# Mixture-of-experts tower: the experts' rows added to the output by accumulating scatters

**Profile.** One profiled execution on the slowest core, in us unless ns is written; L12 is line 12 of the kernel. 1 busy time (PEld: TensorE's weight loads), 2 busy tenths in 40 slices (PEclk: granted clock), 3 DMA queues, 4 the chain that ended last, 5 costly groups with the idle time before them and its releaser, 6 DMA issues. The chain is left out here.

```text
span 1380.0 us, 35920 instructions
## 1 busy us (share of the span) xinstructions
PE 1136.7 (82%) x11313; PEld 921.5 (67%) x11314; DVE 896.9 (65%) x2708; ACT 816.0 (59%) x1674; POOL 859.5 (62%) x1077
## 2 busy tenths in 40 slices
PE   0999999998799999999999998517998899889400
PEld 0678888886567777777777776415777777777400
DVE  1789888985579998999999888611222232223187
ACT  1777777775578777777877776203344443344265
POOL 6888888753327888887888887753353443444333
PEclk9999999999999999999999999658999999999855
DMA  6888888860101111111111111113534554445299
GB/s 206 263 261 259 266 265 271 253 212 1 70 33 58 66 56 54 55 46 46 45 59 54 41 40 41 39 35 105 173 102 160 184 168 140 160 127 191 79 361 323
DMA packets 112343, 185.25 MB, mean 134 GB/s; under 512 B 17181, under 2 KB 80192, under 8 KB 110128
## 3 DMA queue, kind: packets, MB, share of 16 engines
q1 hardware_dynamic: 87952, 134.48, 28.7%
q0 software_dynamic: 24224, 48.72, 11.8%
HBM read 91.73 MB, written 87.62 MB: 130 GB/s over the span
## 5 line engine op out<-in xcount | busy, mean ns | idle before, releaser
L647 POOL DMA_INDIRECT slots<-b_rows,b_sidx x256 | 255.0, 996 | 75.9 <-issue 74.7
L1384 POOL DMA_INDIRECT back<-c_yl,c_dl x97 | 94.3, 973 | 155.3 <-DVE c_yl L1344 131.4
L984 DVE TENSOR_REDUCE b_mxp<-b_s 128x16 f32<-128x2048 f32 x64 | 146.7, 2292 | 55.7 <-PE b_s L686 55.6
L220 POOL DMA_INDIRECT a_emb<-in_table,a_ids x128 | 144.6, 1129 | 41.5 <-issue 35.3
L1310 ACT ACTIVATE c_ht<-c_ph,c_b 128x128 f32<-128x128 f32 x256 | 73.0, 368 | 160.7 <-PE c_ph L1266 160.7
L858 ACT ACTIVATE b_et<-b_s 128x2048 f32<-128x2048 f32 x64 | 120.2, 1878 | 32.7 <-PE b_s L701 30.5
L1302 ACT ACTIVATE c_htl<-c_ph,c_b 128x384 f32<-128x384 f32 (+3 forms) x132 | 73.6, 574 | 55.2 <-PE c_ph L1240 53.1
L1240 PE MATMUL c_ph<-c_xtl,w 128*128 128x384 f32 (+3 forms) x264 | 91.5, 498 | 14.2 <-DVE c_xtl L1335 13.5
L1384 POOL DMA_INDIRECT back<-c_y,c_d x64 | 62.1, 971 | 59.0 <-DVE c_y L1360 47.6
L701 PE MATMUL b_s<-b_qa,b_kp 32*128 32x128 f32 x2048 | 75.1, 283 | 15.2 <-DVE b_mxp L984 15.0
L1266 PE MATMUL c_ph<-c_xt,w 128*128 128x128 f32 x512 | 73.0, 287 | 14.3 <-issue 9.0
(11 more groups left out here) (169 smaller groups left out, 3142.8 us busy)
## 6 DMA issues: line engine op xcount, KB each, us to landing
w<-in_w SPq DMA_DIRECT2D x64, 576.0 KB
slots<-a_zrow SPq DMA_DIRECT2D x64, 528.0 KB, 5.2
back<-b_zeros SPq DMA_DIRECT2D x16, 1024.0 KB, 4.2
d_got<-back SPq DMA_DIRECT2D x32, 512.0 KB, 5.8
out<-d_res POOLq DMA_DIRECT2D x32, 256.0 KB, 5.4
a_prev<-a_emb SPq DMA_DIRECT2D x32, 224.0 KB
a_next<-a_emb SPq DMA_DIRECT2D x32, 224.0 KB
c_x<-slots SPq DMA_DIRECT2D x64, 66.0 KB
```

Of the source, the lines that this page charges most:

```text
L220: nc.gpsimd.indirect_dma_start(emb[e % AHEAD][:, t, :], None, ins["table"], bass.IndirectOffsetOnAxis(ap=ids[:, e * G + t:e * G + t + 1], ...
L647: nc_g.indirect_dma_start(ins["slots"], bass.IndirectOffsetOnAxis(ap=sidx[:, 2 * (z * G + t) + kk:2 * (z * G + t) + kk + 1], axis=0), rows ...
L984: V.tensor_reduce(mxp[:, 16:16 + 4 * P].rearrange("p (k r z) -> p r k z", k=4, z=32)[:, :, :, 0], p_s[:].rearrange("p (r k j) -> p r k j", ...
L1384: nc.gpsimd.indirect_dma_start(ins["back"], bass.IndirectOffsetOnAxis(ap=index, axis=0), rows, None, bounds_check=2 * TOKENS - 1, oob_is_e ...
```

**Starting point.**

| | before |
|---|---|
| median of three executions | 1384.2 us (1381.03 to 1385.22) |
| profiled execution: its time, its span | 1381.74 us, 1380.0 us |
| granted TensorE clock, mean | 0.941 |
| PE busy | 1136.7 us (82%) |
| DVE, ACT, POOL busy | 896.9, 816.0, 859.5 us |
| front part (to the first expert's scatter) | 0 to 945 us |
| experts (`phase3`) | 945 to 1304 us |
| combining (`phase4`) | 1304 to 1380 us |

**Reference program.**

```
h = embedding_conv(x)                           # 128 sequences of 128 tokens, 128 wide, f32
h = h + attention_with_gates(layernorm(h))
y = layernorm(h)
x = y + softmax_attention(layernorm(y))         # 8 heads; the residual that stays
x2 = layernorm(x).reshape(T, 128)               # T = 16384 tokens
gate_v, gate_i = top_k(softmax(x2 @ wr), 2)     # 64 experts, two for each token
gate_v = gate_v / sum(gate_v)
pos = place of the token in its expert's list;  keep = pos < C    # C = 1024
buf[expert, pos] = x2 * keep
out_rows = gelu(buf @ w1 + b1) @ w2 + b2        # for each expert, 128 -> 512 -> 128
h = h + x + sum over the two choices of out_rows[expert, pos] * gate * keep
```

**Modification.**

`phase4`, `back` and its clearing go. The front part stores the residual `h` to the output, group by group, followed by 1,024 spare rows. It puts the gate of a token's first choice into its row in `slots`, as 0.5 - 0.5 tanh(gap / 2). Empty slots get the number of a spare row. In `phase3` VectorE forms the gate, adds the bias as before and then multiplies each tile by its gate; GpSimd scatters the tile into the output with an added `compute_op=ALU.add`. After the scatter of an expert's first tile GpSimd waits until this one and the expert's later tiles have landed, and only then issues the next expert's.

```diff
@@ front part, SyncE @@
-                with sp.Fori(0, BACK_PARTS) as part:
-                    sp.wait_ge(wo_ps, (part + 1) * (GROUPS // BACK_PARTS))
-                    sp.dma_start(ins["back_parts"][bass.ds(part * P, P)], zeros[:]).then_inc(zeroed, 16)
-                sp.wait_ge(zeroed, 16 * BACK_PARTS)
+                with sp.Fori(0, GROUPS) as part:
+                    sp.wait_ge(sum_done, part + 1)
+                    sp.dma_start(ins["acc_seqs"][:, bass.ds(part * G, G)], s.h[:, bass.ds(part * G, G), :]).then_inc(stored, 16)
+                sp.dma_start(ins["acc_seqs"][:, SEQS:SEQS + SPARE], s.h[:, 0:SPARE, :]).then_inc(stored, 16)
+                sp.wait_ge(stored, 16 * GROUPS + 16)
@@ front part, ScalarE, once a group @@
                         nc.scalar.copy(rows[d7][:, :, CHOICE], ixf[:, :, 0]).then_inc(choice_done, 1)
+                        act.wait_ge(gap_done, o + 1)
+                        nc.scalar.activation(bent[:], gap[:, o * G:(o + 1) * G], ACT.Tanh, scale=0.5).then_inc(bent_done, 1)
+                        act.wait_ge(bent_done, o + 1)
+                        nc.scalar.activation(rows[d7][:, :, GATE], bent[:], ACT.Copy, bias=0.5, scale=-0.5).then_inc(gate_done, 1)
@@ phase3, VectorE, later tiles @@
+                            dve.wait_ge(yl_done, until)
+                            dve.reg_add(until, gates_done, 2 * j + 2)
+                            dve.wait_ge(gl_done, until)
+                            for t in range(first, first + n):
+                                last = nc.vector.tensor_scalar(yl[b1_][:, t, :], yl[b1_][:, t, :], gl[b1_][:, t:t + 1], None,
+                                                               ALU.mult)
+                            last.then_inc(outl_done, 1)
@@ phase3, VectorE, first tile @@
+                        dve.wait_ge(y0_done, e2 + 1)
+                        dve.wait_ge(g0_done, 2 * e2 + 2)
+                        nc.vector.tensor_scalar(mine, mine, g0[:, bass.ds(e2, 1)], None, ALU.mult).then_inc(out0_done, 1)
@@ phase3, GpSimd @@
                     def send(index, rows, done):
                         nc.gpsimd.indirect_dma_start(
-                            ins["back"], bass.IndirectOffsetOnAxis(ap=index, axis=0),
-                            rows, None, bounds_check=2 * TOKENS - 1, oob_is_err=False).then_inc(done, 16)
+                            ins["acc"], bass.IndirectOffsetOnAxis(ap=index, axis=0),
+                            rows, None, bounds_check=TOKENS + SPARE * P - 1, oob_is_err=True,
+                            compute_op=ALU.add).then_inc(done, 16)
...
                     if on(2):
-                        pool.wait_ge(y0_done, e2 + 1)
+                        pool.wait_ge(out0_done, e2 + 1)
                         settle(pool, s)
                         send(d0[:, e2:e2 + 1], y0[:, e2, :], sent0)
+
+                        pool.wait_ge(sent0, 16 * e2 + 16)
+                        pool.wait_ge(moved[b2_], issued[b2_])
                     if on(1):
                         by_count(pool, count, later)
@@ build @@
-        phase4(nc, s, ins, out.rearrange("s p n -> p s n"))
```

More of the change, by code:

```diff
@@ L39 @@
 EPS = 1e-5
-BACK_PART = 2048
-BACK_PARTS = TOKENS * 2 // BACK_PART
 NOWHERE = 1 << 24
-TOKEN, CHOICE = P, P + 1
+TOKEN, CHOICE, GATE = P, P + 1, P + 2
+SPARE = 8
 (C_LNG, C_LNB, C_BQK, C_GA0, C_GA1, C_BE0, C_BE1, C_BG0, C_BG1,
@@ L72, in constants @@
     s.h = sb("h_all", [P, SEQS, P])
-    s.gates = sb("gates", [P, SEQS, 2])
     s.counts = sb("counts", [1, E], I32)
@@ L125, in embedding @@
     zrow = sb("zrow", [P, 8, ROW])
+    spare = sb("spare", [P, 8], I32)
     h0 = two("h0_", [P, G, P])
@@ L141, in embedding @@
     b_n, b_x, b_y, b_s, b_vt0, b_vt1, b_o = bank
+    numbered = sem("numbered")
     loaded, edges, zero_made, zeroed = sem("loaded"), sem("edges"), sem("zero_made"), sem("zeroed")
@@ L186, in gpsimd @@
     def gpsimd(pool):
+        nc.gpsimd.iota(spare[:], pattern=[[1, 8]], base=TOKENS, channel_multiplier=8).then_inc(numbered, 1)
         for b in range(2):
@@ L336, in vector @@
         dve.wait_ge(zero_made, 1)
-        V.memset(zrow[:, :, TOKEN:TOKEN + 1], float(NOWHERE)).then_inc(zero_made, 1)
+        dve.wait_ge(numbered, 1)
+        V.tensor_copy(zrow[:, :, TOKEN], spare[:]).then_inc(zero_made, 1)
         dve.wait_ge(loaded, 16 * LOADS)
@@ L463, in front @@
     with ExitStack() as place:
-        zeros = sb("zeros", [P, BACK_PART])
         marks = sb("marks", [P, SEQS], I32)
@@ L493, in front @@
         far = sb("far", [P, SEQS * 2])
-        egap = sb("egap", [P, SEQS])
-        kept = sb("kept", [P, SEQS, 2])
-        gsum = sb("gsum", [P, SEQS])
+        bent = sb("bent", [P, G])
         p_s = bank("s", 2048)
@@ L512, in front @@
             sem(x) for x in ("cum_ps", "cb", "pm", "pos", "spot", "slot"))
-        egap_done, gate_done, counted, zeros_made, zeroed = (
-            sem(x) for x in ("egap", "gate", "counted", "zeros_made", "zeroed"))
+        bent_done, gate_done, counted, stored = sem("bent"), sem("gate"), sem("counted"), sem("stored")
         scattered = [sem(f"scattered{i}") for i in range(4)]
@@ L542, in _ @@
                 sp.wait_ge(loaded, 16 * LOADS)
-                sp.wait_ge(zeros_made, 1)
-                with sp.Fori(0, BACK_PARTS) as part:
-                    sp.wait_ge(wo_ps, (part + 1) * (GROUPS // BACK_PARTS))
-                    sp.dma_start(ins["back_parts"][bass.ds(part * P, P)], zeros[:]).then_inc(zeroed, 16)
-                sp.wait_ge(zeroed, 16 * BACK_PARTS)
+                with sp.Fori(0, GROUPS) as part:
[3 more added lines that the diff above has]
+                sp.wait_ge(stored, 16 * GROUPS + 16)
             @block.gpsimd
@@ L569, in late_constants @@
                     pool.wait_ge(emb.zeroed, 16 * E)
-                    nc_g.memset(zeros[:], 0.0).then_inc(zeros_made, 1)
                     make(nc_g.memset(before_f[:], 1.0))
                     make(nc_g.memset(ones[:], 1.0))
-                    make(nc_g.iota(marks[:], pattern=[[2 * P, SEQS]], base=0,
-                                   channel_multiplier=2))
+                    make(nc_g.iota(marks[:], pattern=[[P, SEQS]], base=0,
+                                   channel_multiplier=1))
                     for b in range(4):
@@ L642, in body @@
                         pool.wait_ge(token_done, z + 1)
-                        pool.wait_ge(choice_done, z + 1)
+                        pool.wait_ge(gate_done, z + 1)
                         settle(pool, s)
@@ L941, in _ @@
                 in_turn(embed, body)
-                act.wait_ge(gap_done, GROUPS)
-                nc.scalar.activation(egap[:], gap[:], ACT.Exp).then_inc(egap_done, 1)
             @block.vector
@@ L1095, in _ @@
                 V.tensor_copy(s.counts[:], base[0:1, :]).then_inc(counted, 1)
[L1096 to L1107, removed]
                 dve.wait_ge(counted, 1)
@@ L1135, in phase3 @@
         d0, dl = sb("d0", [P, E], I32), ring("dl", [P, LATER], I32)
+        g0, gl = sb("g0", [P, E]), ring("gl", [P, LATER])
         xt0, xtl = sb("xt0", [P, P]), sb("xtl", [P, LATER * P])
@@ L1144, in phase3 @@
         moved = [sem(f"moved{i}") for i in range(RING)]
-        sent0 = sem("sent0")
+        sent0, g0_done, gl_done, out0_done, outl_done = (sem(x) for x in ("sent0", "g0", "gl", "out0", "outl"))
         x0_ps, xt0_done, d0_done, h0_ps, ht0_done, y0_ps, y0_done = (
@@ L1318, in _ @@
                 landed = [dve.alloc_register(f"landed{r}") for r in range(RING)]
-                units_done, until = dve.alloc_register("units_done"), dve.alloc_register("until")
+                units_done, gates_done, until = (dve.alloc_register(x) for x in ("units_done", "gates_done", "until"))
                 for reg in landed:
@@ L1322, in _ @@
                 dve.reg_mov(units_done, 0)
+                dve.reg_mov(gates_done, 0)
                 def body(i, quad, ph, on, count):
@@ L1337, in later @@
                                                     ALU.mult, ALU.add).then_inc(xtl_done, 1)
-                            nc.vector.scalar_tensor_tensor(dl[b1_][:, first:first + n], xl[b1_][:, first:first + n, CHOICE],
-                                                           s.experts[:, bass.ds(e1, 1)], xl[b1_][:, first:first + n, TOKEN],
-                                                           ALU.not_equal, ALU.add).then_inc(dl_done, 1)
+                            nc.vector.tensor_copy(dl[b1_][:, first:first + n], xl[b1_][:, first:first + n, TOKEN]).then_inc(dl_done, 1)
+                            part = gl[b1_][:, first:first + n]
+                            nc.vector.scalar_tensor_tensor(part, xl[b1_][:, first:first + n, CHOICE],
+                                                           s.experts[:, bass.ds(e1, 1)], xl[b1_][:, first:first + n, GATE],
+                                                           ALU.not_equal, ALU.subtract).then_inc(gl_done, 1)
```

(58 more changed lines are left out.)

**Forecast.** The prediction took POOL's queue in the experts' stage, 406 us against 359 us, to lengthen that stage by about 45 us; with 78 us of combining gone, 1384 - 78 + 45 = 1351 us, range 1305 to 1435 us.

**Effect.** Run time went up by 5.8%.

The changed kernel takes 1463.5 us (median of four, 1457.2 to 1467.8) against 1382.7 us before (now the median of four). The ratio is 1.0577, with a 95% interval of 1.0551 to 1.0604: it is slower by about 81 us.

What follows compares the result with a forecast made beforehand.

Steps and rivals of the forecast that it cites:

- The gain: After the last scatter: the combining stage and the gap before it go, saving about 78 us.
- The kind of limit: Experts' stage: POOL's queue of 406 us exceeds the 359 us stage, which gets about 45 us longer.
- The step that failed: POOL in the experts' stage: 161 scatter issues at 1.27 us each, gap included, make 204 us.
- The landing waits: POOL's order in the experts' stage: 64 waits at 3.15 us, 3 us landing plus 0.15 us for the wait.
- POOL falls behind there and catches up under experts with many tiles: Experts' stage: POOL lags where experts without later tiles come every 1.9 us, then recovers; stage about 45 us longer.
- the rings of four: Experts' stage: four-deep rings let POOL fall behind and catch up, with some coupling left.
- The slower case that the prediction named: Experts' stage: accumulating scatters land after 5 us, POOL takes 534 us in place of 359, total 1481 us.
- VectorE with the multiplications: Experts' stage: VectorE is busy 93 of 359 us, so the added multiplications fit.
- the front part: Before the experts: one store replaces another, and two small ScalarE instructions a group cost a few us at most.
- the busy times before: Experts' stage: 161 scatters take 204 us of POOL's 359 us, leaving about 155 us to spare.

**Why the prediction was wrong.**

The forecast was a faster kernel at 1351 us; it came out slower, at 1463.5 us.

The main cause, outright: GpSimd's queue became the limit of the experts' stage, because every scatter with an add takes 1.54 us to issue where a plain one took 0.97 us, and because 64 landing waits of about 2.9 us stand in the same queue. The stretch from the first to the last scatter grew from 351.6 to 506.9 us, by 155 us, twice the 76 us that the removed stage gave back. Between these two scatters POOL waited only 25 us for other engines' results. Put into the kernel before, with its combining stage kept, the add alone cost 24 us, the waits alone 53 us, and both 141.5 us.

- The gain was sized right: the prediction took away 78 us with the combining stage, and the time from the last scatter to the end fell by 75.6 us. The kind of limit was right too: with 406 us of POOL against a stage of 359 us, the forecast had POOL's queue set the new length.
- The step that failed: the prediction kept the plain scatter's 1.27 us (0.97 us and the gap of 0.30 us) for all 161 issues and priced the add by its landing alone. An issue with the add and its gap takes 1.84 us, so 161 of them are 296 us and not 204 us. This is most of the 101 us between the predicted 406 us of POOL and the 507 us measured, from the first scatter to the last: about 90 us more of issues and gaps, 25 us of waits for results that the sum left out, less 14 us of landing waits. The rows before had no accumulating scatter, so the term had no row; it should have been a bound and a rival of its own, and was in neither.
- The landing waits were sized well: 64 x 3.15 = 202 us predicted, 187 us measured. The sum hardly shows that an adding scatter waits longer, though: with the waits in the kernel before, POOL's idle time in its own order is 219.4 us for plain and for adding scatters alike. That hides two changes, of which the last section tells.
- "POOL falls behind there and catches up under experts with many tiles" failed too, mainly for the same reason. Two experts with seven later tiles followed one another every 15.7 us before (1008.17 and 1023.83 us). In the changed kernel POOL alone needs longer, as its timeline shows:

```profile
1034.68 1.54 POOL L1393 DMA_INDIRECT out<-c_yl,c_dl  x1 [3.10 <-DVE c_yl L1346]
1036.53 1.54 POOL L1393 DMA_INDIRECT out<-c_yl,c_dl  x1 [0.30 <-issue]
...
1047.59 1.54 POOL L1393 DMA_INDIRECT out<-c_y,c_d  x1 [0.30 <-issue]
1051.91 1.54 POOL L1393 DMA_INDIRECT out<-c_yl,c_dl  x1 [2.77 <-issue]
```

 Eight issues and one landing are 1051.91 - 1034.68 = 17.2 us. At the plain scatter's 1.27 us the eight issues would be 4.6 us shorter (an estimate), and POOL would gain there. With nowhere to catch up, what POOL loses under experts without later tiles stays lost. There one scatter and its wait take 4.6 us, where experts came every 1.9 us on TensorE. Nor did the rings of four keep POOL's lag from TensorE: VectorE waited 81 us for scatters to land before it could use a slot again, which it never did before. The last scatters of the changed kernel:

```profile
1439.69 1.54 POOL L1393 DMA_INDIRECT out<-c_y,c_d  x1 [3.07 <-issue]
1444.55 1.54 POOL L1393 DMA_INDIRECT out<-c_y,c_d  x1 [3.32 <-issue]
1449.19 1.54 POOL L1393 DMA_INDIRECT out<-c_y,c_d  x1 [3.10 <-issue]
```

- The slower case that the prediction named, 1481 us by a landing of 5 us, had nearly the right time by the wrong term.
- VectorE with the multiplications (154 us busy of 512 us) and the front part (the first scatter 1.2 us later) cost little, as said. From the first scatter to the last the changed kernel takes 12 us longer than the kernel before with add and waits (506.9 against 494.9 us, one execution each); with the empty slots of the changed kernel dropped it is 502.7 us, and the median time falls by 10 us, but with overlapping intervals. What these 12 us are stays open.
- TensorE's granted clock fell from a mean of 0.97 to 0.85 in the stage, while it sat idle for a third of it. POOL waited only 25 us for other engines' results between its first and last scatter, so the slower clock can hardly have cost more than that.

No run left the waits out of the changed kernel. The Trainium skill, in "DMA: Bandwidth & Descriptors", "Rules for kernel authors", in the row on an accumulating DMA beside another access of the same bytes, says that the accumulate reads its destination and writes it later, and that what another accumulate writes in between is lost; it asks to wait for the earlier DMA's semaphore. By that row the waits can't simply be dropped from this form. No run here shows a lost addition, because none let the adds of two experts to one row overlap.

**What to carry to other kernels.**

Moving a combining stage into accumulating DMAs moves its cost to the engine that issues them. Count that engine's queue as a whole, issues, gaps and landing waits, against the stage that it must fit into: here 296 + 187 us against 359 us. Two costs that share one slack can't be costed part by part. Of the add's 92 us of longer issues 24 us showed when it stood alone, and of the 173 us of waits 53 us; of both, 265 us, 141.5 us showed. So the slack took up about 120 us with the waits alone and little more with both (an estimate from these runs), where the busy times before promised 155 us. Even a cost that fits the slack can show in part.

**What the runs showed of the hardware.**

The add makes the issue of an indirect scatter of 128 rows of 512 bytes longer, from 0.97 to 1.54 us, whether empty slots are dropped or written, and splits its transfer. The software queue of the kernel before, then of the same kernel with the add alone (packets, MB, share of the DMA engines):

```profile
q0 software_dynamic: 24224, 48.72, 11.8%
```

```profile
q0 software_dynamic: 42256, 48.75, 15.4%
```

The bytes are nearly the same, the packets 18,032 more: 112 for each of the 161 scatters, which is what 128 packets in place of 16 would give.

The wait for a landing, counted from the end of the issue, is longer beside a weight load, and the add lengthens it a little. Below, the time in brackets ahead of a scatter is the wait for the landing of the one before it, with the gap of 0.30 us. In the kernel before with the waits alone, a scatter early in the stage and two of the last:

```profile
988.55 0.97 POOL L1384 DMA_INDIRECT back<-c_y,c_d  x1 [4.79 <-issue]
...
1345.73 0.97 POOL L1384 DMA_INDIRECT back<-c_y,c_d  x1 [2.64 <-issue]
...
1352.29 0.97 POOL L1384 DMA_INDIRECT back<-c_y,c_d  x1 [2.16 <-issue]
```

With the add on top, the same two of the last:

```profile
1432.12 1.54 POOL L1384 DMA_INDIRECT back<-c_y,c_d  x1 [3.11 <-issue]
...
1439.91 1.54 POOL L1384 DMA_INDIRECT back<-c_y,c_d  x1 [2.20 <-issue]
```

The first pair differs by 0.47 us, the second by 0.04 us. Each of these runs has 63 such waits, read from its timeline and sorted by whether a load of an expert's weights (576 KB) was issued between 4.5 us before the scatter and 2 us after its start:

| | plain scatters, waits alone | with the add |
|---|---|---|
| no load near: mean (range), how many | 2.51 us (2.16 to 2.87), 26 | 2.85 us (2.20 to 3.45), 36 |
| a load near: mean, how many | 4.16 us, 37 | 4.27 us, 27 |
| waits above 4 us, all with a load near | 25 | 16 |
| sum of all 63 | 219 us | 218 us |

So with the add each kind took longer, but fewer waits met a weight load, and the two sums come out alike. In the changed kernel, with all rows written, the waits with no load near took 3.08 us on average, and all 18 above 4 us have one near. That the load itself delays the landing, and not something that comes with it, is not shown.

The Trainium skill, in "DMA: Bandwidth & Descriptors", "Anatomy of one DMA", gives a fixed cost of about 2.0 us for a DMA, setup and completion together, most of it completion; the plain scatter's 2.2 us from issue to landing are near it.
